# Graph attention on one core: the weighted half of a quad ten steps behind its scores in place of eleven

### What does this kernel compute?

```python
e = xl[src] + xr[dst]
e = jnp.where(e >= 0, e, NEG_SLOPE * e)
score = jnp.einsum('ehd,hd->eh', e, att)
m = jax.ops.segment_max(score, dst, num_segments=N)
ex = jnp.exp(score - m[dst])
denom = jax.ops.segment_sum(ex, dst, num_segments=N)
alpha = ex / (denom[dst] + SM_EPS)
agg = jax.ops.segment_sum(alpha[:, :, None] * xl[src], dst, num_segments=N)
```

### Which lines change?

The lag of the weighted half behind the scores is one step shorter, and with it those of the sums, the spreads and the stores. In the steps of a closing, `factor` moves from the start of the fourth (at == 3) to the end of the third, `spread_factor` and `rescale` from the fifth to the fourth, and the spread that goes ahead of the sums with them. VectorE's share of the products of the last quads comes behind `less_tops` where both are in the third step.

```diff
-WEIGH_LAG = RUN + 3
+WEIGH_LAG = RUN + 2
 CLOSE_LAG = WEIGH_LAG + 1
 SPREAD_LAG = WEIGH_LAG - 1
 STORE_LAG = CLOSE_LAG + 4
@@ VectorE, quad(q) @@
                 if at == 0:
                     linear(o)
-                if at == 3:
-                    factor(o)
...
-                if at == 4:
+                if at == 3:
                     rescale(o)
                 v = q.ago(WEIGH_LAG)
-                if v.known() and SHARED <= v.k < QUADS:
+                if v.known() and SHARED <= v.k < QUADS and at != 2:
                     share_weights(v)
                 w = q.ago(SPREAD_LAG)
-                if at == 4 and q.since(SPREAD_LAG) and w.exists():
+                if at == 3 and q.since(SPREAD_LAG) and w.exists():
                     spread(w)
                 if q.since(CLOSE_LAG):
                     add_sums(q.ago(CLOSE_LAG))
-                if at != 4 and q.since(SPREAD_LAG) and w.exists():
+                if at != 3 and q.since(SPREAD_LAG) and w.exists():
                     spread(w)
...
                 if at == 2:
                     less_tops(o)
+                    if v.known() and SHARED <= v.k < QUADS:
+                        share_weights(v)
                 if live:
                     scores(q)
+                if at == 2:
+                    factor(o)
```

### What did one profiled run look like?

The page is one execution under the profiler, slowest core; times in us unless marked ns, Lnnn a source line. Parts: engine busy times, 40 slices in busy tenths (PEclk is TensorE's granted clock), DMA queues, the critical chain, the costliest instruction groups (busy, mean ns, idle before and its releaser), DMA issues. The chain is left out here.

```text
span 1685.4 us, 24483 instructions
## 1 busy us (share of the span) xinstructions
PE 1219.6 (72%) x5659; PEld 864.9 (51%) x5659; DVE 1089.0 (65%) x2307; ACT 841.1 (50%) x3252; POOL 820.0 (49%) x849
## 2 busy tenths in 40 slices
PE   7845777777777777777776677776777648389995
PEld 5423655555555555555554455554555436356663
DVE  7634866767667756767766766775667859404444
ACT  3311356656556656655665666564656633122221
POOL 5743156555555555555655465554554244502223
PEclk9966988997898888987898879898988887589997
DMA  6553346555556555655656466654555224344340
GB/s 181 162 164 94 87 138 164 155 161 158 143 156 160 162 157 148 170 157 144 170 157 161 137 160 158 158 157 134 155 150 142 81 66 159 120 127 129 104 128 19
DMA packets 167497, 237.47 MB, mean 141 GB/s; under 512 B 40112, under 2 KB 134017, under 8 KB 167406
## 3 DMA queue, kind: packets, MB, share of 16 engines
q1 hardware_dynamic: 123310, 130.22, 26.2%
q0 software_dynamic: 41216, 103.67, 24.3%
q10 hardware_dynamic: 2880, 2.66, 0.5%
HBM read 189.57 MB, written 48.91 MB: 141 GB/s over the span
## 5 line engine op out<-in xcount | busy, mean ns | idle before, releaser
L1078 POOL DMA_INDIRECT gathered_rows<-d_xl,e_idx x576 | 547.0, 950 | 450.9 <-ACT e_prod L1507 228.4
L1507 ACT ACTIVATE e_prod<-gathered_rows,e_prod 128x64 f32<-128x64 f32 x2728 | 671.4, 334 | 10.7 <-issue 4.7
L1452 PE MATMUL bank<-e_prod,e_selt 128*128 128x260 f32 x1408 | 397.4, 426 | 163.8 <-DMA gathered_rows<-in_src_dram,n_row_of 70.4
L1452 PEld LDWEIGHTS bank<-e_prod,e_selt 128*128 128x128 f32 x1408 | 282.7, 209 | 246.3 <-issue 194.5
L1398 PE MATMUL bank<-e_xr,e_sel 128*128 128x256 bf16 x2112 | 335.9, 297 | 80.5 <-issue 67.4
L1398 PEld LDWEIGHTS bank<-e_xr,e_sel 128*128 128x128 bf16 x2112 | 219.2, 106 | 187.2 <-issue 113.1
L1152 DVE TENSOR_TENSOR e_edge<-bank,gathered_rows 128x512 f32<-128x512 f32 x176 | 119.8, 681 | 287.0 <-remote 258.7
L1403 PE MATMUL bank<-gathered_rows,ident 128*128 128x256 f32 x704 | 234.9, 416 | 19.7 <-issue 19.5
L1169 DVE TENSOR_REDUCE e_score<-e_edge 128x16 f32<-128x1024 f32 x176 | 213.0, 1210 | 0.3
L1503 ACT ACTIVATE e_prod<-e_diff 128x16 f32<-128x16 f32 x176 | 39.4, 224 | 307.6 <-remote 226.5
L1403 PEld LDWEIGHTS bank<-gathered_rows,ident 128*128 128x128 f32 x704 | 120.1, 213 | 28.9 <-issue 22.3
(11 more groups left out here) (315 smaller groups left out, 1129.8 us busy)
## 6 DMA issues: line engine op xcount, KB each, us to landing
e_xr<-d_xr SPq DMA_DIRECT2D x176, 192.0 KB
d_hist<-e_acc SPq DMA_DIRECT2D x176, 130.0 KB
e_drow<-d_rel SPq DMA_DIRECT2D x176, 128.0 KB
w_rows<-in_L_ffn_w_dram SPq DMA_DIRECT2D x16, 1024.0 KB, 7.2
gathered_rows<-d_xl,e_idx POOLq DMA_INDIRECT x576
d_in<-lambda_w SPq DMA_DIRECT2D x18, 350.7 KB
e_rows<-d_rows SPq DMA_DIRECT2D x22, 192.5 KB
x_rows<-in_x_dram SPq DMA_DIRECT2D x8, 512.0 KB, 4.8
```

The costliest lines, as they stand in the source:

```text
L1078: pool.indirect_dma_start(xl[:, q.slot * G + g, :], None, m.d_xl, bass.IndirectOffsetOnAxis(ap=column, axis=0)).then_inc(gathered[q.slot], 16)
L1452: last = pe.matmul(ps_agg[b], selt[:, b, g, :], flat(prod[:, b, g, :, :]), start=(g == 0), stop=(g == G - 1))
L1507: last = act.activation(prod[:, b, g, h, 0:HEAD], xl[:, q.slot * G + g, h * HEAD:h * HEAD + HEAD], ACT.Copy, scale=prod[:, b, g, h, HEAD:H ...
```

### What were the times without the change?

| what | before |
|---|---|
| median of 3 runs | 1702.39 us (1701.48 to 1705.54) |
| the profiled execution's own time | 1687.2 us |
| its span | 1685.4 us |
| TensorE, VectorE, ScalarE, GpSimd busy in the span | 72%, 65%, 50%, 49% |
| attention loop, 235 to 1310 us: the same four busy | 782.14, 751.58, 658.83, 590.05 us of 1075 |
| mean granted TensorE clock in that stretch, share of full speed | 0.87 |

### What happened to the run time?

Run time went up by 11.2%.

| what | before | after |
|---|---|---|
| median, ten runs of each side by side | 1702.42 us (1689.07 to 1710.49) | 1892.58 us (1888.97 to 1896.84) |
| ratio, 95% interval | 1 | 1.1122 [1.1089, 1.1154] |
| the profiled execution's own time, its span | 1687.2, 1685.4 us | 1895.09, 1893.4 us |
| mean granted TensorE clock, share of full speed | 0.866 | 0.818 |
| mean time of one run of eight quads in the loop | 54.6 us | 64.5 us |

The account below looks back on a forecast made before the run. Nearly balanced TensorE, VectorE and ScalarE, with the closing's chain just binding: 65 us lost over about 21 closings, a third off for drain and hidden delay, about +43 us, giving 1745 us (1690 to 1775); slower by over 0.3% with 0.70.

Parts of the forecast that it names:

- the chain of the closing: Attention loop's closing: first sums, unable to start sooner, delay edge sums; VectorE loses some 3.2 us per closing, 65 us.
- A third taken off for the drain and for stops that hide the delay: One drain step less saves some 4 us, and VectorE's long stops may hide part of the delay; a third off.
- The edge sums seem not to wait for gathered rows, so I count nothing for that: Gather ring: slots come free one step earlier, and GpSimd waits 179.7 us for them; counted as nothing.
- The rival, that the stops are late transfers and an earlier refill shortens them (1640 us): Stops before VectorE's edge sums: earlier ring refill takes 2 us off most of 43, hiding the delay; faster given 0.20.

### Why the prediction had the sign and missed the size

Forecast were 43 us, measured 190 us. The loss has two parts: about 112 us are the chain of the closing, which was forecast, though too small; about 79 us are longer stops of VectorE around GpSimd's gathers, which the prediction had set to nothing. By stops are meant waits for which the profile names no instruction as releaser; a series is a row of gathers with less than 1 us between them. With three of four gathers taken out of both kernels, they took 1354.47 and 1466.11 us, 112 us apart; the rest of the 190 us needs the gathers. VectorE's waits in the whole kernels divide it nearly in half: 17 runs took 160 us longer, with 80 us of waits at the spread of the closing and 81 us more of such stops. By this the chain would be 99 us in 21 closings, so the split is known to some 20 us.

**The chain of the closing: the right place, too small a size.** The prediction said that with ten steps the first sums stand ahead of the fifth step's edge sums in TensorE's order, cannot start sooner since the differences come no sooner, and so hold VectorE 3.2 us per closing, 65 us in all (21 times 3.2 us are 67 us). It took the chain to be just binding already in the kernel before; the row that it read names the spread, not the products, as the last thing that TensorE waited for. The trace of the changed kernel shows the order that was forecast: differences at 918.30 us, first sums at 922.95, edge sums only from 926.54. But with most gathers left out of both kernels the cost was 5.3 us per run of eight quads (43.03 less 37.73 us). Two things were left out of the forecast. VectorE stops not first at the fifth step's edge sums but in the fourth step, in front of the spread that there goes ahead of the accumulation and writes into a tile that the first sums must have read: 4.7 us in each closing. And TensorE, idle for 3.4 and then 2.4 us, was granted 0.50 of its clock there, 1.2 of 2.4 GHz, where the kernel before had 1.00; the eight matmuls of the first sums took 3.54 to 3.81 us in place of 1.99 us. The Trainium skill, "TensorE: Matmul & The Clock Gate", section "What's actually happening", tells of an array that runs at 1.2 GHz when it has been idle; the trace agrees, with 0.50 granted behind these idle times. How much of the 5.3 us would stay at the full clock was not tried; the sums alone were 1.6 to 1.8 us longer. Taken from the 4.7 us of the wait, that leaves some 3 us (an estimate from these figures), which is near the 3.2 us that were forecast.

**A third taken off for the drain and for stops that hide the delay: the wrong direction.** The long stops of VectorE did not take up the delay of the chain. In stretches that hold the same 17 runs, the stops grew from 262 to 343 us. The drain, forecast at 4 us less, was not measured by itself.

**"The edge sums seem not to wait for gathered rows, so I count nothing for that": the step that failed.** The stop read below is indeed not a wait for rows: TensorE's semaphore ended it. But it does not follow that the moment at which slots come free costs nothing. With the products alone one step earlier, and every sum, spread and rescale left in place, the kernel took 1765.30 us, 63 to 72 us more than before (by the medians and by the ratio), and the waits at the spread were under 2 us in all. With the same edit and three of four gathers left out the loss was 5 us. So the earlier products cost time only together with the gathers. That gathers at other moments are enough for such a loss is shown by regrouping the gathers of the kernel before, with no lag changed: it cost as much as the whole change (1901.45 us).

What these stops are can be read in one of them. While GpSimd issues a long series of gathers, one each 1.25 us, the results of TensorE are acted on late: the last matmul of some edge sums is recorded to end at 928.95 us, its semaphore goes up at 935.54, and VectorE, which had waited since 929.1, starts at 935.57; the next results come at 940.6, when VectorE and ScalarE go on together, 2.4 us after the series' last gather ended at 938.28. The Trainium skill, "Perfetto Trace Analysis", section "Tensor Engine Instruction (MATMUL, LD_WEIGHTS)", tells that the recorded end of a matmul is computed from its size, and that its semaphore goes up only once the result is acknowledged as written; the trace agrees that the two can lie apart, with 6.6 us between the recorded end and the semaphore. Why they lie so far apart while gathers are issued is not shown.

Why a series of gathers becomes longer can be read in the same stretch. During the wait for the differences and the products behind them GpSimd stood 10.63 us without a free slot; then three quads' products came, each in 4.1 us, less than the 5.0 us that a quad's four gathers take, so that twelve gathers followed without a gap. In stretches of 17 runs there were 16 series of twelve before and 31 after. In the kernel before, VectorE's stops, each put down to the series that had begun last, were 0.2, 3.8 and 8.5 us per series of four, eight and twelve. At these figures the changed kernel's 3, 20 and 31 series would bring 340 us of stops (an estimate); 343 us were measured, and 262 us before. So in the changed kernel the longer series are by number enough to account for the longer stops. With the products alone earlier they are not: 17, 34 and 17 series would bring 277 us, and 330 us were measured, as a series of eight came with 5.0 us of stops. Where a series falls within the steps must count as well, and this stays open.

**The rival, that the stops are late transfers and an earlier refill shortens them (1640 us): fallen.** The earlier refill did not take 2 us off each stop. Before VectorE's edge sums they were 48 of 4.4 us in 17 runs of the kernel before, 41 of 5.3 us with the products alone earlier, and 40 of 4.8 us in the changed kernel. And with one plain load of SyncE per quad in place of GpSimd's four gathers, the same bytes moved faster (226 against 155 GB/s) and VectorE had no wait left; the kernel took 1355.30 us.

The sum, as it should have stood: 21 closings of 5.3 us are 111 us for the chain, and some 79 us for the stops around the gathers, which the trace of before alone did not give, but which could have widened the range upward.

### What carries over to other kernels?

Before a lag is shortened, follow the chain that no lag can shorten through the new program order of every engine on it, as far as the tiles that the last of them releases, and cost it at the clock that the idle time ahead of it will leave. A wait with no named releaser is a cost that the change can move either way: look at what another engine does when it begins and when it ends, here GpSimd's series of gathers, before setting it to nothing. The cheapest test of such a suspicion is to take most of that engine's work out of both kernels and see which part of the difference stays.

### What did the runs show of the hardware?

GpSimd's gathers, 0.95 us each and 1.25 us apart, cost this kernel far more than their bytes. In the stop shown, in a series of twelve, VectorE could act on a result of TensorE only 6.6 us after the recorded end of the matmul, and on the next, with ScalarE, only 2.4 us after the series had ended. Over 17 runs of the kernel before, VectorE's waits without a named releaser were 0.2 us per series of four gathers, 3.8 us per series of eight and 8.5 us per series of twelve, and none of them ended later than 2.5 us after a series' last gather; with the gathers grouped into longer series they were 19.6 us per series of twenty. With three of four gathers left out from the second turn of the ring on, VectorE had no wait in the loop and the kernel took 1354.47 us in place of 1702.58; with the same bytes fetched by plain loads of SyncE it took 1355.30 us. What in the chip ties the two together is not shown by these runs; nor was a real replacement of the gathers tried, since the plain load fetched rows that are not the edges' own.
